# Silus of a scan chunk in four pairs, and the projection to B and C a step later

**Profiler page.** How to read it: one execution, slowest core, us unless ns; L and a number is a source line. 1 busy time by engine, 2 the same in 40 slices (tenths; PEclk the granted TensorE clock), 3 DMA queues, 4 the chain that set the end, 5 groups by cost and what they waited for, 6 DMA issues and landing times. The chain is left out here.

```text
span 1743.3 us, 26107 instructions
## 1 busy us (share of the span) xinstructions
PE 1260.3 (72%) x5848; PEld 894.2 (51%) x5911; DVE 1472.7 (84%) x2748; ACT 880.5 (51%) x1750; POOL 1164.8 (67%) x772
## 2 busy tenths in 40 slices
PE   6556666758567566765856756646699999999995
PEld 2334344435434444443543444445478888788553
DVE  3899999999999999999999999995566667666587
ACT  4756656656655655665656564431233333333233
POOL 0746746759858866975985885875477555555674
PEclk9788789679688778977968877776899999999998
DMA  8112002103202301310320230625766555555685
GB/s 275 43 36 71 16 25 67 43 28 111 87 5 95 127 2 56 121 49 28 110 87 3 84 126 1 254 69 180 238 198 207 173 170 182 170 176 171 248 285 188
DMA packets 103886, 200.60 MB, mean 115 GB/s; under 512 B 16496, under 2 KB 63728, under 8 KB 102768
## 3 DMA queue, kind: packets, MB, share of 16 engines
q1 hardware_dynamic: 78544, 129.22, 24.2%
q0 software_dynamic: 21024, 66.09, 10.1%
q10 hardware_dynamic: 4224, 4.19, 0.7%
HBM read 124.74 MB, written 74.71 MB: 114 GB/s over the span
## 5 line engine op out<-in xcount | busy, mean ns | idle before, releaser
L937 POOL TENSOR_TENSOR dbu<-dtu,bb 128x1024 f32<-128x1024 f32 x256 | 603.7, 2359 | 268.8 <-DVE hc L1033 264.4
L1024 DVE TENSOR_TENSOR_SCAN h<-da_ps,carry,dbu 128x512 f32<-128x512 f32 x512 | 627.1, 1265 | 34.6 <-ACT da_ps L861 27.2
L861 ACT ACTIVATE da_ps<-early_room,a_neg 128x512 f32<-128x512 f32 x512 | 348.5, 681 | 323.1 <-DVE h L1024 321.5
L759 PE MATMUL y_ps<-identity,hc 128*128 128x128 f32 x2048 | 342.5, 324 | 115.1 <-DVE hc L1033 114.0
L759 PEld LDWEIGHTS y_ps<-identity,hc 128*128 128x128 f32 x2048 | 307.7, 170 | 39.1 <-issue 24.1
L736 PE MATMUL px<-early_room 128*128 128x512 f32 x576 | 307.5, 665 | 13.8 <-issue 7.0
L1479 POOL DMA_INDIRECT results<-g,place x224 | 214.8, 959 | 150.4 <-issue 97.2
L1033 DVE TENSOR_TENSOR hc<-h,cb_ps 128x1024 f32<-128x1024 f32 x256 | 307.4, 1201 | 6.6 <-PE cb_ps L748 2.9
L748 PE MATMUL cb_ps<-bc,sel 128*128 128x512 bf16 x194 | 90.1, 465 | 298.3 <-DVE hc L1033 298.3
L748 PEld LDWEIGHTS cb_ps<-bc,sel 128*128 128x128 bf16 x256 | 26.3, 103 | 512.0 <-DVE hc L1033 495.8
L1366 PE MATMUL ps<-early_room,gT 128*128 x896 | 233.4, 383 | 0.4
(11 more groups left out here) (193 smaller groups left out, 1548.0 us busy)
## 6 DMA issues: line engine op xcount, KB each, us to landing
xg<-expert_rows SPq DMA_DIRECT2D x224, 160.0 KB
bb<-b_rows SPq DMA_DIRECT2D x128, 256.0 KB, 3.3
early_room<-results SPq DMA_DIRECT2D x32, 768.0 KB, 6.0
early_room<-guT_d SPq DMA_DIRECT2D x8, 1024.0 KB, 14.4
expert_rows<-pads POOLq DMA_DIRECT2D x2, 2560.0 KB, 10.5
early_room<-xT_d SPq DMA_DIRECT2D x8, 512.0 KB, 3.8
xr<-x_d SPq DMA_DIRECT2D x8, 512.0 KB, 5.2
x_rows<-x SPq DMA_DIRECT2D x8, 512.0 KB, 4.1
```

The source lines that it names most:

```text
L759: mm = pe.matmul(y_ps[:, t, m * P:(m + 1) * P], hc[:, s % 2, m, t * P:(t + 1) * P], ident[:], is_transpose=True, start=(s % NST == 0 and m ...
L861: act.activation(da_ps[:, m, :], dt[par][:, mt, :], ACT.Exp, scale=a_neg[:, mt, n:n + 1]).then_inc(da_full, 1)
L937: pool.tensor_tensor(dbu[:, s % 2], dtu[:, MH * half:MH * (half + 1), :], bb[:, n, :].unsqueeze(1).to_broadcast([P, MH, CH]), ALU.mult).th ...
L1024: ve.tensor_tensor_scan(h[:, s % HR, m, :], da_ps[:, m, :], dbu[:, s % 2, m, :], carry[:, n, m0 + m:m0 + m + 1], ALU.mult, ALU.add).then_i ...
```

**Starting point.**

| What | Value |
|---|---|
| Time, median of 3 | 1743.89 us |
| Time of the profiled execution | 1745.56 us |
| Its span | 1743.3 us |
| VectorE busy | 1472.7 us (84%) |
| TensorE busy | 1260.3 us (72%) |
| GpSimd busy | 1164.8 us (67%) |
| ScalarE busy | 880.5 us (51%) |
| Scans L1024 | 512 of 1265 ns, 34.6 us idle before them, of which 27.2 us for the decays |
| Decays L861 | 512 of 681 ns |

**Reference program.**

```python
xz = x @ W_in.T
x_in, z = split(xz, 2)                        # 512 channels each
xc = silu(causal_conv(x_in, W_conv, 4 taps) + b_conv)
dt = softplus(xc @ W_dt.T + b_dt)
Bm, Cm = xc @ W_B.T, xc @ W_C.T               # 16 states
h_t = exp(dt_t * A) * h_(t-1) + dt_t * B_t * xc_t
y_t = sum over states of h_t * C_t
x = layernorm(x + (y * silu(z)) @ W_out.T)
# then: softmax router, 6 of 32 experts, shared expert, layernorm
```

**Change tried.** One pair of silus moves: the silus of Z 2 and Z 3 stand in ScalarE's step 10 instead of 11, SILU 0 and 1 in step 11 instead of 10, SILU 2 and 3 in step 13 instead of 11. On TensorE the projection to B and C starts in step 13 instead of 12. TensorE still makes Z 2 in step 8 and Z 3 in step 9, and ScalarE still takes up B and C in step 15.

```diff
 PE_STEPS = {
     5: [("Z", 0)], 6: [("RK", SIDE), ("Z", 1)], 8: [("Z", 2)], 9: [("Z", 3)],
-    10: [("GT", SIDE)], 12: [("BC", 0), ("GT", SIDE + 1)], 14: [("DT", 0), ("GT", SIDE + 2)],
+    10: [("GT", SIDE)], 12: [("GT", SIDE + 1)], 13: [("BC", 0)], 14: [("DT", 0), ("GT", SIDE + 2)],
     16: [("DT", 1), ("GT", SIDE + 3)], 18: [("DT", 2)], 20: [("DT", 3)],
 ACT_STEPS = {
-    8: [("Z", 0), ("Z", 1)], 10: [("SILU", 0), ("SILU", 1)], 11: [("Z", 2), ("Z", 3), ("SILU", 2), ("SILU", 3)],
-    12: [("GT", SIDE)], 14: [("GT", SIDE + 1)],
+    8: [("Z", 0), ("Z", 1)], 10: [("Z", 2), ("Z", 3)], 11: [("SILU", 0), ("SILU", 1)],
+    12: [("GT", SIDE)], 13: [("SILU", 2), ("SILU", 3)], 14: [("GT", SIDE + 1)],
     15: [("BC", 0)], 16: [("GT", SIDE + 2)], 17: [("DT", 0)], 18: [("ABS", 0), ("GT", SIDE + 3)], 19: [("EXP", 0)],
```

**Effect.** The edit cost 1.7% of the run time.

The changed kernel takes 1774.84 us (median of four runs, 1773.69 to 1777.18) against 1744.76 us for the kernel before beside it: 1.0171 times as long, 95% interval 1.0155 to 1.0187, or 30.1 us more. It is slower, and the time lies in the forecast range.

A forecast was written before the change was run, and what follows sets the result against it. VectorE was taken to set the pace in the scan. Stalls of 6.3 us per chunk against 2.9, 3.4 more over seven chunks, with 1.2 for the last chunk's Z, gave 25 us: 1769 us, 8 in 10 between 1757 and 1780.

The forecast's parts named there:

- VectorE sets the pace: In the scan, a plain VectorE step is about 3.5 us; a silu burst between two decays costs what exceeds VectorE's slack.
- Z 3 comes too late for step 10: Z 3 leaves TensorE at 811.92, so the next scans could start near 814.7 against 812.28: 2.4 us per chunk.
- ScalarE enters step 11 behind: ScalarE starts step 11 about 1.1 us late, so the silu pair there stalls the scans 1.8 us.
- A silu pair in a plain step: Such a pair is 1.62 us shorter on ScalarE than the group of four and would stall about 0.7 us.
- The projection to B and C, a step later: It arrives some 3.2 us after the product; with two evictions and a decay, the scan waits 1.4 us.
- Seven chunks of 6.3 us of stalls: Stalls per chunk after the change: 2.4 + 1.8 + 0.7 + 1.4 = 6.3 us, against 2.9 before.
- Table loads: Splitting the group of four adds one silu table load and its way back, 2.57 us of ScalarE per chunk.
- the Z of the last chunk: An extra 1.2 us for the last chunk's Z, added to the loss of the seven chunks.
- what the change gives back: About 0.5 us per chunk of waiting for TensorE, counted in the 2.9 us before and absent from the 6.3 after.
- the old group of four: Before the change, four silus held ScalarE 5.37 us and the scans started 2.34 us late.
- The way to a faster kernel: Z 3 and the projection come in time, only two plain pairs stall, 1.4 against 2.9 us: 1733 us; faster 0.05.

**Why the prediction was right, and which of its terms were mis-sized.**

The forecast was 25 us slower; 30.1 us were measured (1744.76 to 1774.84 us).

**Main cause.** The silus of Z 2 and Z 3 moved a step forward on ScalarE, while TensorE went on making Z 3 where it did. ScalarE takes its work in order, so in a chunk in the middle it waited 3.25 us for Z 3, and the next decay, for which VectorE's scans wait, stood behind. With Z 2 and Z 3 made one step earlier on TensorE, and nothing else altered, the kernel took 1747.6 us instead of 1774.84: about 27 us of the loss.

The whole change comes apart into three measured parts. The kernel before took 1745.47 us beside these runs. With the projection to B and C alone a step later it took 1753.41 us, 7.9 more. With the silus in four pairs as well, and Z 2 and Z 3 a step earlier on TensorE, it took 1747.6 us, 5.8 less. With Z 2 and Z 3 left where they were it is the changed kernel, 1774.84 us (measured beside 1744.76 for the kernel before), 27.2 more. So the two inputs that come late are the loss, and the split together with the earlier Z is a gain. What the earlier Z does to the kernel with three groups of silus no run shows.

**VectorE sets the pace, and what counts is its waiting for decays.** So forecast; the scans' wait for decays rose from 27.2 to 55.6 us, 28.4 us, and the span by 28.1 us.

**Z 3 comes too late for step 10, at 2.4 us per chunk.** Measured 2.39 us in five of the eight chunks; 3.29 and 4.16 us in the first two and 4.94 in the last. In the second chunk VectorE has no rows to place beside that step. TensorE took 3.60 us for Z 2 there, at a granted clock of 0.50 (1.2 GHz), and went from its transposes to Z 3 without waiting for VectorE.

**ScalarE enters step 11 behind and that pair stalls 1.8 us.** Measured 1.60 us. That this is a consequence of the late Z 3 and not of the pair is shown by the run with Z earlier, where the same pair in the same step stalled 0.73 us in the chunks in the middle.

**A silu pair in a plain step stalls 0.7 us.** Measured, for the pair of step 13, 0.72 to 0.73 in the chunks in the middle, 0.80 at most.

**The projection to B and C, a step later, costs 1.4 us per chunk.** Measured 0.74 us in the first chunk and 1.26 to 1.35 in the six that follow. Moved alone on the kernel before, it cost 7.9 us. In the changed kernel it costs about as much: taking up B and C a step later as well brought the kernel with the early Z from 1747.6 to 1741.47 us, 6.1 us, and left 0.42 us of the stall in a chunk in the middle.

**Seven chunks of 6.3 us of stalls.** That is 44.1 us, and 44.5 were measured. That the two are so close is in part luck: step 10 stalled 2.6 us more than forecast, in the first two chunks, and steps 11 and 15 together 2.6 us less.

**Table loads.** Seven more silu loads and as many back, 14 of 1.28 us, stayed in the kernel with Z made earlier, whose time was 1.0008 times that of the kernel before; with B and C in time too it was 0.9977 times. So the loads are not the loss. What they cost by themselves no run shows, as none leaves them out. ScalarE is busy 51% of the span, and what counts is how far a burst overruns the slack between two decays. Before the change the group of four held ScalarE for 5.37 us and stalled the scans 2.34 us. A pair with its own two loads held it 3.75 us and stalled them 0.7 us in a plain step, and not at all beside VectorE's placing of rows.

The Trainium skill (ScalarE: Activation LUTs, Rules for kernel authors) advises to do all of one table set before switching. By that rule the split should cost, and here it didn't: with the later projection in both, four pairs and the earlier Z took 1747.6 us, and three groups of silus, as before the change, 1753.41.

**The terms that were mis-sized.** The first is the Z of the last chunk, put at 1.2 us. There the stall is 4.94 us against 1.00 before, 3.9 us more, by the timelines of VectorE before and after:

```profile
1101.33 2.46 DVE L1024 TENSOR_TENSOR_SCAN h<-da_ps,carry,dbu 128x512 f32<-128x512 f32 x2 [1.00 <-ACT da_ps L861]
```

```profile
1125.72 2.46 DVE L1025 TENSOR_TENSOR_SCAN h<-da_ps,carry,dbu 128x512 f32<-128x512 f32 x2 [4.94 <-ACT da_ps L862]
```

TensorE's timeline of the changed kernel at that place:

```profile
1117.76 1.92 PE L760 MATMUL y_ps<-identity,hc 128*128 128x128 f32 x8 [5.20 <-DVE hc L1034]
1119.47 3.42 PE L737 MATMUL px<-early_room 128*128 128x512 f32 x4
```

After 5.20 us of idling TensorE ran the transposes in 1.92 and Z 3 in 3.42 us, where a chunk in the middle has 1.04 and 1.88. The granted clock was 0.50 over the transposes and 0.55 over Z 3 (1119.4 to 1122.9), so nearly all at the lower level, 1.2 GHz; in the chunk in the middle it was 1.00, 2.4 GHz, over Z 3 (827.8 to 829.8). The forecast's 2.4 us rests on a Z 3 of 1.88 us. The longer durations make 2.4 us, an estimate from these rows, of the 2.55 us by which this stall exceeds the 2.39 of the middle.

The other term is what the change gives back: 0.5 us per chunk of the product waiting for TensorE, 3.5 us in all, was counted as gone; that wait had been 2.9 us in all, and only 1.8 of it went (to 1.1 us). The two terms are 2.7 and 1.7 us, 4.4 together. Against them the old group of four had stalled 17.8 us in seven chunks, not the 16.4 of the forecast. With this the sum comes to some 28 us, as the profiled spans have it (28.1). The medians lie 2 us further apart; no trace shows why, but the profiled execution of the changed kernel was its fastest (1773.69 us).

**The way to a faster kernel.** It was named as Z 3 and the projection coming in time after all, 1733 us. Built, with Z made earlier and B and C taken up later, it gave 1741.47 us: faster, by less than half of what was named. In seven chunks the pairs and the projection still stalled 17.2 us, not 9.8. In the last six, 0.42 to 0.49 us each was left after step 16, where nothing was expected, and most of the rest is in the first two of the seven, where 1.04 and 1.25 us stood after step 10 and 1.60 after step 11.

**What to carry to other kernels.**

Where engines take units from tables in order, read for each unit the time at which its input lands and the time at which the consumer reaches it; a unit moved one step forward needs its producer moved too, or the wait is paid by whatever stands behind it. Count a burst on a side engine against the slack of the engine that sets the pace, not by its own length: two shorter bursts with more overhead in sum can be cheaper than one that overruns. And take the durations for a sum from several stages: the same projection took 1.88 us in a chunk in the middle and 3.42 in the last.

**What the runs showed of the hardware.**

A change of function cost just its load here: in the changed kernel the decay before step 13's pair starts at 840.34 and takes 0.68 us, the load starts at 841.03, and the first silu follows its 1.28 us at 842.32.

```profile
840.34 0.68 ACT L862 ACTIVATE da_ps<-early_room,a_neg 128x512 f32<-128x512 f32 x1
841.03 1.28 ACT L823 ACT_TABLE_LOAD   x1
842.32 1.15 ACT L823 ACTIVATE early_room<-early_room 128x512 f32<-128x512 f32 x2
```

The Trainium skill (ScalarE: Activation LUTs, What ACT_TABLE_LOAD costs) states about 1283 ns for the load and 1380 ns for a drain, 2.66 us per switch. The load agrees with this trace to the nanosecond (1283 ns); between decay and silu there is no room for a drain here, so that the measured price of this switch is 1.28 us.
